# Attention steps: scores and weighting regrouped two and two, placings paired, late keys and values in the last steps, projection in the tail

**Trace summary.** One profiled execution on the slowest core, in us unless ns is written; L12 is line 12 of the kernel. 1 busy time (PEld: TensorE's weight loads), 2 busy tenths in 40 slices (PEclk: granted clock), 3 DMA queues, 4 the chain that ended last, 5 costly groups with the idle time before them and its releaser, 6 DMA issues. The chain is left out here.

```text
span 872.5 us, 16427 instructions; the slowest of 8 cores (864.0 to 872.5 us)
## 1 busy us (share of the span) xinstructions
PE 781.7 (90%) x4899; PEld 377.7 (43%) x4899; DVE 471.6 (54%) x797; ACT 459.8 (53%) x998; POOL 165.0 (19%) x233
## 2 busy tenths in 40 slices
PE   5879999999988888898998999988799998998998
PEld 2434323223233344456665555643222222254898
DVE  3258777875771035865356454337988886015221
ACT  4436776777667623444446145233368887941221
POOL 5430211321303003321040230120100101103200
PEclk9979999999999999999999999999999999997999
DMA  6998401111003108200000000059200256007000
GB/s 149 133 185 118 53 16 29 55 30 29 13 2 82 55 8 254 73 1 1 1 2 1 2 1 2 1 93 168 33 1 2 15 194 207 14 2 198 21 2 13
DMA packets 55025, 49.21 MB, mean 56 GB/s; under 512 B 22313, under 2 KB 46014, under 8 KB 54942
## 3 DMA queue, kind: packets, MB, share of 16 engines
q1 hardware_dynamic: 54942, 48.16, 25.4%
HBM read 40.48 MB, written 6.05 MB: 53 GB/s over the span
## 5 line engine op out<-in xcount | busy, mean ns | idle before, releaser
L896 DVE TENSOR_REDUCE first_mx<-first_ps 128x2 f32<-128x1024 f32 (+4 forms) x136 | 144.2, 1096 | 53.2 <-PE first_ps L975 34.7
L867 ACT ACTIVATE first_prob<-first_ps 128x512 f32<-128x512 f32 (+4 forms) x272 | 135.4, 564 | 41.9 <-PE first_ps L1003 31.8
L896 DVE TENSOR_REDUCE last_mx<-last_ps 128x2 f32<-128x1024 f32 (+1 forms) x104 | 117.1, 1179 | 20.8 <-PE last_ps L975 20.0
L867 ACT ACTIVATE last_prob<-last_ps 128x512 f32<-128x512 f32 (+1 forms) x208 | 111.9, 598 | 27.1 <-PE last_ps L1003 26.2
L1003 PE MATMUL last_ps<-last_late_qpack,last_late_kpack 112*128 112x512 bf16 (+1 forms) x208 | 65.9, 388 | 3.5 <-ACT last_prob L867 2.2
L1003 PE MATMUL first_ps<-first_cross_qpack,first_cross_kpack 112*128 112x512 bf16 (+1 forms) x208 | 65.2, 387 | 2.8 <-ACT first_prob L867 1.3
L1018 PE MATMUL last_ps<-last_prob,all_late_vals 128*17 128x512 f32 (+3 forms) x536 | 58.3, 507 | 0.8 <-ACT last_work L851 0.8
L1018 PE MATMUL first_ps<-first_prob,first_cross_vals 128*17 128x512 f32 (+2 forms) x496 | 57.2, 533 | 0.7 <-ACT first_work L851 0.6
L975 PE MATMUL first_ps<-first_cross_kpack,first_cross_qpack 48*128 48x512 bf16 (+1 forms) x256 | 37.6, 340 | 11.6 <-DMA first_cross_qpack<-cross_qspill 7.0
L1003 PEld LDWEIGHTS last_ps<-last_late_qpack,last_late_kpack 112*128 112x128 bf16 (+1 forms) x208 | 16.9, 98 | 69.4 <-issue 67.2
L1961 PE MATMUL local_ps<-local_hnT,local_w 128*128 128x256 f32 (+1 forms) x192 | 44.6, 382 | 1.7 <-DVE local_hnT L1793 1.1
(11 more groups left out here) (337 smaller groups left out, 1276.4 us busy)
## 6 DMA issues: line engine op xcount, KB each, us to landing
tail_w<-in_L_ffn_W SPq DMA_DIRECT2D x8, 1024.0 KB, 13.0
first_cross_kpack<-cross_kspill SPq DMA_DIRECT2D x24, 200.1 KB, 6.7
last_late_kpack<-late_kspill SPq DMA_DIRECT2D x24, 200.1 KB, 7.1
moe_w<-in_L_ffn_W SPq DMA_DIRECT2D x8, 512.0 KB, 8.2
local_w<-in_L_ffn_w SPq DMA_DIRECT2D x2, 1364.0 KB
late_kspill<-first_beside_parts SPq DMA_DIRECT2D x6, 300.8 KB, 4.1
first_work<-first_den_spill SPq DMA_DIRECT2D x28, 64.0 KB, 2.1
first_cross_qpack<-cross_qspill SPq DMA_DIRECT2D x24, 64.0 KB, 5.5
```

The costliest lines, as they stand in the source:

```text
L867: nc.scalar.activation(prob[0:rows, i % PROBS, q0:T], ps[0:rows, SCORE_BANK + i % S2_RING, q0:T], ACT.Exp, scale=SCALE).then_inc(exp_done, 1)
L896: nc.vector.tensor_reduce(out, src, AX_X, ALU.max).then_inc(jobs.taken["dve"], 1)
```

**Old kernel.**

| | us |
|---|---|
| median of 3 runs | 879.61 (878.72 to 899.13) |
| the profiled execution | 874.28 |
| its span, slowest core (core 5) | 872.5 |
| spans of the eight cores | 864.0 to 872.5 |
| PE busy | 781.7 (90%) |
| DVE busy | 471.6 (54%) |
| ACT busy | 459.8 (53%) |
| POOL busy | 165.0 (19%) |
| steps of "first" on core 5, from its first score to its last weighting | 96.7 to 312 |
| "last" on core 5, from its first placing to its last sum | 591 to 786 |

**Reference program.**

```python
x = x + L0_xattn(layernorm(x), ctx_512)   # causal self attention + attention to the context, 16 heads of 16, then Wp
x = x + L0_ffn(layernorm(x))              # two layers of windowed attention and gated feed-forward
x = x + L1_xattn(layernorm(x), ctx_512)   # attention to the context, then Wo
x = x + L1_ffn(layernorm(x))              # mixture of 8 experts, top 2
# in each attention, for T = 512 queries and 512 (self) or 1601 (context) keys:
scores = einsum('bhqd,bhkd->bhqk', q, k) * 0.25
out = einsum('bhqk,bhkd->bhqd', softmax(scores), v)
```

**Change tried.** Three kinds of constants change: two scores instead of three come ahead of the weighting in steps with other jobs; the placings use two bank pairs and handle two heads at a time, each with the 32 rows it needs in place of all 128, and one ACT copy for both; they are put between the first 22 looks of the opening rather than between all. The late keys and values go to steps 53 to 66. The spreading of a group's inverted sums gets its own place in the DMA queue's order. The projection of the first groups moves behind the last weighting: tile 0 before the sums of the last group are read, tile 1 while they are inverted, tiles 2 and 3 ahead of the last group's own matmuls. The warming matmul of the opening of "last" moves into the looks.

```diff
+LAST_LOOK = 53
-LEAD_SCORES = 3
+LEAD_SCORES = 2
-SUMS, FILL_BANKS = 2, [4, 5, 6]
+SUMS, FILL_BANKS = 2, [4, 6]
...
-        fills += [(("place", it, c, kind, hh), "act") for c in range(CT) for hh in range(H // CT) for kind in "qk" if kind in it.placed]
+        fills += [(("place", it, c, kind, hh), "act") for c in range(CT) for hh in (0, 1, 4, 5) for kind in "qk" if kind in it.placed]
...
-    lead = fills[0:HG] if groups[0][0].placed else []
+    lead = fills[0:HG // 2] if groups[0][0].placed else []
     opening, more_fills = list(lead), fills[len(lead):]
+    spots = (through[0] - 4) // 2
     for i, entry in enumerate(through_ring(-1)):
-        opening += [entry] + more_fills[len(more_fills) * i // len(through_ring(-1)):len(more_fills) * (i + 1) // len(through_ring(-1))]
+        opening.append(entry)
+        if i % 2 and i // 2 < spots:
+            opening += more_fills[len(more_fills) * (i // 2) // spots:len(more_fills) * (i // 2 + 1) // spots]
...
+    def invert_step(n):
+
+        return first_step[n + 1] + (4 if groups[n + 1][0].KT > NT else 5)
...
+            def spread_sums(n):
+
                 sp.wait_ge(inverted, n + 1)
...
                     if sums_step(n) == s and n < NGR - 1:
                         turn_sums(n)
+                    if n < NGR - 1 and s == invert_step(n):
+                        spread_sums(n)
...
-                    nc.scalar.activation(dst[0:ROWS, 8 * c + hh, 0:T], bank[0:ROWS, 0:T], ACT.Copy if kind == "q" else ACT.Identity,
-                                         bias=bias).then_inc(mine.taken["act"], 1)
+                    nc.scalar.activation(dst[0:ROWS, 8 * c + hh:8 * c + hh + 3:2, 0:T], fill.two_banks(job)[0:ROWS, :, 0:T],
+                                         ACT.Copy if kind == "q" else ACT.Identity, bias=bias).then_inc(mine.taken["act"], 1)
...
+                if n == 0 and it.placed:
+                    keep_warm(nc, jobs.two_banks(job)[:, 0, :], k, 1)
...
                     for part in range(3):
-                        ins = nc.tensor.matmul(bank[0:ROWS, 0:T], store["into"][kind][part][:, hh, :], parts[:, part, 0:T],
-                                               start=(part == 0), stop=(part == 2))
+                        for other in range(2):
+                            block = slice(D * (hh - hh % 2 + 2 * other), D * (hh - hh % 2 + 2 * other + 2))
+                            ins = nc.tensor.matmul(fill.two_banks(job)[0:ROWS, other, 0:T], store["into"][kind][part][block, hh + 2 * other, :],
+                                                   parts[block, part, 0:T], start=(part == 0), stop=(part == 2))
...
             for job, _ in opening:
                 make(job)
-                if groups[0][0].placed and job[0] == "look":
-                    keep_warm(nc, ps[:, AV_BANK, :], k, 1)
+            for job, _ in fills[-len(FILL_BANKS):]:
+                pe.wait_ge(*fill.taken_at(job))
...
-                if s >= STEPS - NT:
-                    project(s - (STEPS - NT))
             for s in range(STEPS - LAG, STEPS):
                 weigh(s)
+            project(0)
             for t in range(NT):
...
             ins.then_inc(den_mm, 1)
+            project(1)
             pe.wait_ge(den_inv, 1)
...
                 ins.then_inc(spread_mm, 1)
+            project(2)
+            project(3)
...
-             "values_first": False, "steps": (NT + 2, NG * (selfs.KT + cross.KT) - 6)}])
+             "values_first": False, "steps": (LAST_LOOK, NG * (selfs.KT + cross.KT) - 1)}])
```

More of the change, by code:

```diff
@@ L925, in _ @@
                 for n in range(NGR - 1):
-                    if s == first_step[n + 1] + (4 if groups[n + 1][0].KT > NT else 5):
+                    if s == invert_step(n):
                         invert(n)
@@ L967, in look @@
                         pe.wait_ge(it.packed[kind, g // 2, LEAD], PACKED[LEAD])
-                    elif kind in it.placed and not it.causal and (qt, ch) == (0, 0):
+                    elif kind in it.placed and (qt, ch) == (0, 0):
                         for h in (g * HG + first, g * HG + first + 1):
-                            pe.wait_ge(*fill.taken_at(("place", it, h // 8, kind, h % 8)))
+                            pe.wait_ge(*fill.taken_at(("place", it, h // 8, kind, h % 8 - (h % 4 & 2))))
                 ring_free(pe, job)
+                if n == 0 and it.placed:
+                    keep_warm(nc, jobs.two_banks(job)[:, 0, :], k, 1)
                 for t, to in tiles:
@@ L996, in score @@
                     pe.wait_ge(odd_copied, n + 1)
-                if i == 0:
-                    for job, _ in fills[-len(FILL_BANKS):]:
-                        pe.wait_ge(*fill.taken_at(job))
                 if i >= S2_RING:
```

**Predicted.** PE's order was taken to bound the kernel where the change acts; 4 + 2 + 3.5 + 2 + 4 + 1 = 16.5 us off 879.6 gave 863 us, range 852 to 877.

**Effect.** New time over old: 1.020, so slower.

The changed kernel takes 895.9 us (median of 20 runs) against 878.1 us of the kernel before (20 runs): 1.020 of its time, 95% interval 1.017 to 1.023. It is slower; 863 us, 0.983, was forecast. The profiled execution took 890.7 us. Ratios and intervals leave out executions in which the cores of one die ran at a lower granted clock and longer than the others.

What follows compares the result with a forecast made beforehand.

Steps and rivals of the forecast that it cites:

- Opening of 'last': Opening of the phase "last": already bound by DVE, the placings left at its end go; about 2 us off.
- Opening of 'first': Opening of the phase "first": paired placings take half of PE's time, DVE's looks then bound it; about 4 us off.
- two blocks at once, half of PE's time: Opening of "first": paired placings run two blocks at once in half of PE's time; DVE's idle time returns, about 4 us.
- Projection to the tail: End of steps: wait for a division gone in "first", 3.5 us; projections leave steps, partly open in tails, 2 us.
- two and two: Steps with looks: same PE work, jobs on ACT between steps hurt less; some 85 steps at 0.05 us, 4 us off.
- late keys and values: Matmuls leave steps that PE bounds, enter the last 14, where ACT and PE are nearly full; nearly neutral, 1 us off.
- The rival written down for "no gain": Late jobs save nothing and cost about 15 us in steps 53 to 66; 884 us; no chance of its own given.

**Why the prediction was wrong.**

Forecast was a gain of 16.5 us; the kernel lost 2.0%. The main cause of the loss is the warming matmul of the opening of "last": the change moves it from behind each look (its place in TensorE's wait for DVE) to between the wait for the look's banks and the look itself. With that matmul taken away and all else kept, the stretch from first look to first score in "last" fell from 45.9 to 38.6 us, at the same half clock; in the kernel before it takes 36.4. The kernel then took 879.9 us, 1.003 of the kernel before in place of 1.020. Of this step of 15 us a part lies in stretches that the matmul is not in; between two kernels timed together, with the placings spread evenly, taking it away gave 8.0 us. The second cause is nearly as large: TensorE's half clock reaches into the steps of both phases and cost about 6 us there.

- *"Opening of 'last': DVE-bound already, the placings left at its end go, about 2 us off."* This step failed. The stretch was DVE-bound in the kernel before (busy 34.5 of 36 us) while each look followed DVE's release at once. The changed kernel took 9.5 us more, not 2 less, for the same 34.6 us of DVE's work. 7.3 us of this left with the warming matmul. The prediction has no term for the move of this matmul, though the diff shows it. The end gained something: from largest scores to first score 5.9 us in place of 7.1. Removal was tried and not another place, so that it is the position, and not the matmul's mere presence at half clock, is argued: with it behind the looks, at full clock, DVE of the kernel before worked without a gap.
- *"Opening of 'first': TensorE's time on placings halves, DVE's looks bound it, about 4 us off."* Failed too: 4.5 us more. The forecast had DVE's looks bound the stretch once TensorE had less to do; instead DVE waited for looks more. The jobs come two and three at a time behind every second look, into a ring of two bank pairs that ACT empties in 1.0 us each, and DVE waits for looks, 13.1 us in place of 4.7. With the jobs spread evenly, the largest scores came after 35.8 in place of 46.4 us, the first score after 49.2 in place of 52.4, and the kernel took 1.009. The part "two blocks at once, half of PE's time" was right: six narrow matmuls, two heads, took 0.85 us at full clock, where three of 128 rows, one head, took 0.81. The Trainium skill, "TensorEngine Tiling (Array Packing)", section Key Properties, says that tiles of the array operate independently; the trace agrees.
- The granted clock was not in the prediction at all: it was put at nothing. It fell to 0.50 at 69 us, behind TensorE's waits of 0.59 and 1.02 us among the shortened placings, and at 592 us, behind 2.0 us of waiting for the two first pair copies, and stayed there until 110 and 650 us. The openings end 12 us before that, and the steps behind them are bound by TensorE (busy 10.9 of 11 us): the first four took 14.4 and 14.6 us in the changed kernel, and 10.8 and 12.2 us with the parts of the change other than the placings', at full clock. These 3.6 and 2.4 us match the 3.9 and 2.3 us that the steps and tails miss of their gain (217.8 and 155.9 us against 213.9 and 153.6). With every gap filled by warming matmuls the clock was at 1.00 there and the first four steps took 10.8 and 12.1 us. In the opening of "last" the half clock alone costs less: without the warming matmul it took 38.6 us in place of 36.4. But it makes the warming matmul dearer: with placings over 128 rows and a clock of 0.86 the largest scores came after 36.2 us, at 0.50 after 40.0, and in the kernel before after 29.3. In the first opening no cost of it shows: with placings over 128 rows the clock was at 1.00 almost to the largest scores, and these came after 46.9 us in place of 46.4. With the jobs spread evenly and the warming matmul gone the kernel was at 1.001, with the clock still falling.
- *"Projection to the tail, two and two, late keys and values: 3.5 + 2 + 4 + 1 us off."* Right in sum, for these parts alone: without the placings' part the kernel took 0.989 (0.982 to 0.995), some 10 us less, the steps and tails of the two phases 4.9 and 2.4 us shorter by the traces. Which of the terms has what share was not tried. From last score to last projection matmul it is 11.2 us in both phases, against 9.6 and 10.0 before, so the projections lie partly open, as foreseen. The wait of 4.1 us before the projection went, but a new one of 4.0 to 4.9 us came in its place, for the store of late keys.
- The rival written down for "no gain", late keys and values that cost 15 us in the last steps, did not happen: the parts with them were a gain. That the time, 896 us, lies on the side of that rival's 884 us has other causes.

The rewrite of the openings alone (placings, their banks and spots, the warming matmul) gave 1.024. What stays open: why the clock did not come back from 592 to 650 us while TensorE was busy 52 of 58 us, and what this rewrite would cost at full clock. What a version with warming behind the looks would gain was not tried, since the placings' pairs now fill the bank that it used.

**What to carry to other kernels.**

A filler (warming, prefetch, a side job) belongs in the wait itself: behind the job that the next engine wants, ahead of the wait. Between the wait and that job it holds that job up, here by 0.51 us at half clock, for 26 looks; taking the 26 away gave 7.3 us back. When a job is made shorter, look at who fed on its position: batches of it can hold up the feeding of the engine that bounds the stretch, and the gaps it leaves can cost TensorE its clock, also in the stretch that follows: here the first 12 us of the steps.

**What the runs showed of the hardware.**

TensorE's granted clock stayed at 0.50 from 592 to 650 us while the trace shows it busy 52.1 of 58 us: 40.3 of 46 us with looks of 48 rows, narrow placings and full warming matmuls on zeros, then 11.9 of 12 us with the first steps, scores over 112 rows and weightings. Then it was 1.00. In the kernel before, the clock had held at 1.00 with TensorE busy 29.0 of 36 us. The clock fell behind waits of 0.6 to 2.0 us. Placings in two blocks of 32 rows, issued twice, kept it at 1.00 from 69 to 90 us, so narrow rows alone do not make it fall. The Trainium skill, "TensorE: Matmul & The Clock Gate", section "What's actually happening", says that the throttled clock is the default and activity releases it. The fall behind waits agrees; from 592 to 650 us the trace shows no release, and the measurement decides.
